# Head of two attention layers: keys of batch 1 made first, five maxima ahead on two bank pairs, far queries on GpSimd, fills moved

### Which function is being tuned?

```python
x = x + tanh(g_xattn[0]) * L0_xattn(layernorm(x), ctx, ctx, mask_BxSxS2)   # softmax(-QK/sqrt(8) + mask) V
x = x + tanh(g_ffn[0])   * L0_ffn(layernorm(x))                            # 8 experts, top 1
x = x + tanh(g_xattn[1]) * L1_xattn(layernorm(x), ctx, mask_SxS2)          # softmax((QK + mask)/sqrt(128)) V Wout
x = x + tanh(g_ffn[1])   * L1_ffn(layernorm(x))                            # 8 experts, top 2
```

### What was edited?

Keys first: `start` makes one key third (first layer) or two (second layer) of batch 1 in `wide[1]` before the maxima, and the rest between the maxima of batch 0. The three value thirds of batch 1 come after these, in `aux`: one before the turn of the first shift, one after the second maximum ahead, one after the fourth. The maxima ahead alternate between `ring` and `wide[1]`, and in the first layer the shift is turned before them. The split of the far queries moves from VectorE to GpSimd. In the first layer the fill of the second key buffer moves from GpSimd to ScalarE, and that of the third behind the far queries on GpSimd.

```diff
--- before.py
+++ after.py
@@ -196,7 +196,8 @@
             nc.vector.memset(ones_f[:, :], 1.0).then_inc(const, 1)
             nc.vector.memset(v_sb[:, :, :, :, 0:1], 1.0).then_inc(const, 1)
             nc.vector.memset(v_sb[:, :, :, :, 33:34], 1.0).then_inc(const, 1)
-            nc.vector.memset(wide[0][32:64, :, :], 0.0).then_inc(const, 1)
+            for i in range(2):
+                nc.vector.memset(wide[i][32:64, :, :], 0.0).then_inc(const, 1)
             nc.vector.memset(mx[:, :, :, :, :], 0.0).then_inc(const, 1)
             nc.vector.memset(ident_m[:, :, :], 0.0).then_inc(side_set, 1)
             nc.vector.memset(ones_q[:, 0, :].bitcast(F32), BF16_ONES).then_inc(const, 1)
@@ -212,7 +213,7 @@
                 .then_inc(zeroed, 1)
             pool.wait_ge(zeroed, 1)
 
-        CONST = 9
+        CONST = 10
 
 
 
@@ -553,6 +554,8 @@
             PIECES = 4
             differ = differs[L]
             KEYS_MADE, VALUES_MADE = (0, 0) if L == 0 else (1, 1)
+            UP_FRONT = 1 if L == 0 else 2
+            KEYS_AT = {4: 1, 6: 2} if L == 0 else {4: 2}
 
             def k_count(b, th=0):
                 return 3 * (b - KEYS_MADE) + th
@@ -610,7 +613,9 @@
                     i.then_inc(s["v_made"], 1)
 
             def ring_at(k):
-                return wide[0] if k < STEPS and k % 2 else ring
+                if k < STEPS:
+                    return (ring, wide[0])[k % 2]
+                return wide[1] if k < STEPS + AHEAD and (k - STEPS) % 2 else ring
 
             def max_scores(pe, b, n, masked):
 
@@ -623,8 +628,10 @@
                 if b == QB and n == 0:
                     pe.wait_ge(s["q_far_stacked"], 16 * TERMS)
                     pe.wait_ge(s["q_ones_far"], 32)
-                if k >= STEPS:
+                if k >= STEPS + AHEAD:
                     pe.wait_ge(s["ring_done"], k)
+                elif k == STEPS + 1:
+                    pe.wait_ge(s["k_f_ready"], k_count(1, UP_FRONT - 1) + 1)
                 elif k >= 2:
                     pe.wait_ge(s["ring_done"], k - 1)
                 cols = slice(TK * th, TK * th + TK)
@@ -660,7 +667,7 @@
                 if CH * b + c >= 2:
                     pe.wait_ge(s["exp_ready"], CH * b + c - 1)
                 elif c == 1:
-                    pe.wait_ge(s["v_copied"], v_count(2))
+                    pe.wait_ge(s["ring_done"], STEPS + AHEAD - 1)
                 if c == ROWS_AT + 2 and b + 1 < B:
                     pe.wait_ge(s["shift_copied"], b + 2)
                 if masked and c in (0, 3, 7):
@@ -799,29 +806,33 @@
             def pe_rounds(pe):
                 def start(masked):
                     pe.wait_ge(s["q_scaled"], 4 if L == 0 else 3)
-                    for f in range(2):
-                        if f == 0 and ctx_count(1):
-                            pe.wait_ge(s["ctx_in1"], ctx_count(1))
+                    for th in range(UP_FRONT):
                         for half in range(2):
-                            v_proj(pe, 1, f, half, wide[1][:, f, :], None)
+                            k_proj(pe, 1, th, half, wide[1][:, th, :], None)
                     if L == 0:
                         pe.wait_ge(s["v_copied"], 3)
                     pe.wait_ge(s["q_near_stacked"], 16 * TERMS)
                     pe.wait_ge(s["q_ones_near"], 32)
                     for n in range(STEPS):
                         max_scores(pe, 0, n, masked)
-                        if n in (4, 6, 8):
-                            th = n // 2 - 2
+                        if n in KEYS_AT:
+                            th = KEYS_AT[n]
                             for half in range(2):
-                                k_proj(pe, 1, th, half, aux,
-                                       (s["k_f_ready"], k_count(1, th)) if k_count(1, th) else None)
-                        if n == 10:
-                            for half in range(2):
-                                v_proj(pe, 1, 2, half, aux, (s["k_f_ready"], k_count(2)))
-                    max_scores(pe, 1, 0, masked)
+                                k_proj(pe, 1, th, half, aux, (s["k_f_ready"], k_count(1, th)))
+
+                    def values(f):
+                        for half in range(2):
+                            v_proj(pe, 1, f, half, aux,
+                                   (s["v_copied"], v_count(1, f)) if f else (s["k_f_ready"], k_count(2)))
+
+                    values(0)
+                    if L == 1:
+                        max_scores(pe, 1, 0, masked)
                     turn_shift(pe, 0, 0).then_inc(s["shift_turned"], 1)
-                    for n in range(1, AHEAD):
+                    for n in range(L, AHEAD):
                         max_scores(pe, 1, n, masked)
+                        if n in (1, 3):
+                            values((n + 1) // 2)
 
                 pe.wait_ge(s["flag_set"], 1)
                 seen = pe.value_load(flag[0:1, 0:1], min_val=0, max_val=1)
@@ -978,6 +989,17 @@
                 nc.vector.tensor_copy(part[1], rest).then_inc(s["q_mid_ready"], 1)
                 dve.wait_ge(s["q_mid_ready"], n)
                 nc.vector.tensor_tensor(part[2], rest, part[1], ALU.subtract).then_inc(s["q_lo_ready"], 1)
+
+            def pool_far_queries(pool):
+
+                f, rest = q_f[:, QA:NTOK], q_rest[:, QA:NTOK]
+                pool.wait_ge(s["q_hi_ready"], 3)
+                pool.wait_ge(s["q_scaled"], 4 if L == 0 else 3)
+                nc.gpsimd.tensor_tensor(rest, f, q_far[0], ALU.subtract).then_inc(s["q_rest_ready"], 1)
+                pool.wait_ge(s["q_rest_ready"], 2)
+                nc.gpsimd.tensor_copy(q_far[1], rest).then_inc(s["q_mid_ready"], 1)
+                pool.wait_ge(s["q_mid_ready"], 2)
+                nc.gpsimd.tensor_tensor(q_far[2], rest, q_far[1], ALU.subtract).then_inc(s["q_lo_ready"], 1)
 
             def dve_batch(dve, b):
                 for c in range(CH):
@@ -1173,13 +1195,14 @@
                                                 ALU.subtract).then_inc(s["k_lo_ready"], 1)
 
                     for b in range(KEYS_MADE, 2):
-                        if b == 1 and L == 0:
-                            pool.wait_ge(s["compare_reduced"], PIECES)
-                            for i in (1, 2):
-                                nc.gpsimd.memset(k_stack[:, i, :, :].rearrange("p h k -> p (h k)").bitcast(F32), BF16_ONES)\
-                                    .then_inc(s["filled"], 1)
                         for th in range(TH):
                             split(b, th)
+                    pool.wait_ge(s["shift_lo_ready"], 1)
+                    pool_far_queries(pool)
+                    if L == 0:
+                        pool.wait_ge(s["compare_reduced"], PIECES)
+                        nc.gpsimd.memset(k_stack[:, 2, :, :].rearrange("p h k -> p (h k)").bitcast(F32), BF16_ONES)\
+                            .then_inc(s["filled"], 1)
                     for b in range(B):
                         if b > 0:
                             pool_shift(pool, b)
@@ -1247,15 +1270,17 @@
                             act_v(act, 0, f, (aux, bank[0], bank[1])[f])
                         act.wait_ge(s["ones_kept"], 1)
                         stack_q_ones(act, slice(0, QA), s["q_ones_near"])
-                    for f in range(2):
-                        act_v(act, 1, f, wide[1][:, f, :])
+                    if L == 0:
+                        fill(1)
                     for th in range(TH):
-                        act_k(act, 1, th, aux)
-                    act_v(act, 1, 2, aux)
+                        act_k(act, 1, th, wide[1][:, th, :] if th < UP_FRONT else aux)
+                    act_v(act, 1, 0, aux)
                     nc.scalar.activation(warm[:, :], ones_f[:, 0:1], ACT.Exp)
                     act.wait_ge(s["shift_turned"], 1)
                     copy_shift(act, 0)
                     send_shift(act, 0)
+                    for f in (1, 2):
+                        act_v(act, 1, f, aux)
                     for b in range(B):
                         act_batch(act, b)
                     act_u(act, B - 1)
@@ -1337,7 +1362,6 @@
                     dve_first_parts(dve)
                     for n in range(AHEAD):
                         dve_max(dve, 1, n)
-                    dve_queries(dve, q_far, slice(QA, NTOK), 3, 2)
                     for b in range(B):
                         dve_batch(dve, b)
                     dve_head(dve)
```

### What did one profiled run look like?

One profiled execution on the slowest core, in us unless ns is written; L12 is line 12 of the kernel. 1 busy time (PEld: TensorE's weight loads), 2 busy tenths in 40 slices (PEclk: granted clock), 3 DMA queues, 4 the chain that ended last, 5 costly groups with the idle time before them and its releaser, 6 DMA issues. The chain is left out here.

```text
span 1065.8 us, 36132 instructions
## 1 busy us (share of the span) xinstructions
PE 958.7 (90%) x15724; PEld 605.5 (57%) x15724; DVE 641.7 (60%) x925; ACT 605.1 (57%) x868; POOL 384.0 (36%) x511
## 2 busy tenths in 40 slices
PE   4248999999999988899967699999999999969998
PEld 3124666666666666454434366666666666735554
DVE  5765666666666666354245666666666666534643
ACT  6025666667667667354323467766666666643543
POOL 2944544455445510021003255544555444000000
PEclk9567999999999999899996699999999999999999
DMA  9885666667666544334513655665456553112342
GB/s 231 184 230 146 181 182 193 173 175 195 186 176 183 162 120 110 107 114 135 151 48 103 176 153 131 161 155 142 119 143 157 145 144 90 44 30 85 102 135 84
DMA packets 123603, 151.34 MB, mean 142 GB/s; under 512 B 20688, under 2 KB 109593, under 8 KB 122994
## 3 DMA queue, kind: packets, MB, share of 16 engines
q1 hardware_dynamic: 121582, 148.35, 51.7%
q10 hardware_dynamic: 1236, 0.45, 0.2%
q0 software_dynamic: 624, 0.17, 0.2%
HBM read 71.32 MB, written 0.67 MB: 68 GB/s over the span
## 5 line engine op out<-in xcount | busy, mean ns | idle before, releaser
L914 DVE TENSOR_REDUCE mx<-ring 120x2 f32<-120x1000 f32 x372 | 446.2, 1199 | 234.3 <-PE ring L637 234.2
L893 ACT ACTIVATE e_sb<-wide 128x896 f32<-128x896 f32 (+1 forms) x384 | 351.9, 917 | 207.7 <-PE wide L671 176.5
L694 PE MATMUL bank<-e_sb,v_sb 128*32 128x168 f32 (+1 forms) x3072 | 191.3, 320 | 4.1 <-ACT e_sb L893 1.7
L637 PE MATMUL ring<-shared,q_all 64*56 64x500 bf16 x1488 | 154.4, 404 | 34.0 <-DVE mx L914 23.9
L671 PE MATMUL wide<-q_all,shared 64*128 64x56 bf16 x6144 | 152.6, 187 | 2.6 <-issue 1.5
L1715 DVE TENSOR_TENSOR u_all<-ffb,e_sb 128x448 f32<-128x448 f32 x128 | 77.2, 636 | 121.9 <-DMA e_sb<-gate_scratch 74.6
L595 PE MATMUL bank<-ctx_sb,w_k 128*128 128x250 f32 x364 | 132.1, 450 | 8.5 <-DMA ctx_sb<-in_ctx_t 6.0
L1167 POOL TENSOR_TENSOR k_f<-k_f,k_hi 128x500 f32<-128x500 f32 x93 | 108.7, 1169 | 67.5 <-ACT k_f L851 61.3
L671 PEld LDWEIGHTS wide<-q_all,shared 64*128 64x128 bf16 x6144 | 109.8, 96 | 35.9 <-issue 4.8
L606 PE MATMUL bank<-w_v,ctx_sb 128*128 128x128 f32 (+1 forms) x696 | 122.9, 300 | 1.4 <-ACT k_f L851 1.4
L1497 PE MATMUL wide<-u_all,w_sb 128*128 128x448 f32 x256 | 118.0, 548 | 3.7 <-DVE u_all L1715 3.7
(11 more groups left out here) (209 smaller groups left out, 745.5 us busy)
## 6 DMA issues: line engine op xcount, KB each, us to landing
shared<-k_hi SPq DMA_DIRECT2D x288, 125.0 KB, 3.1
shared<-k_mid SPq DMA_DIRECT2D x192, 125.0 KB, 3.0
ctx_sb<-in_ctx_t SPq DMA_DIRECT2D x31, 750.0 KB, 5.3
shared<-k_lo SPq DMA_DIRECT2D x96, 125.0 KB, 3.3
mask_sb<-in_mask SPq DMA_DIRECT2D x102, 109.4 KB
ffb<-in_fw SPq DMA_DIRECT2D x32, 256.0 KB, 3.7
w_sb<-in_fw SPq DMA_DIRECT2D x32, 256.0 KB, 2.7
e_sb<-gate_scratch SPq DMA_DIRECT2D x32, 224.0 KB, 3.5
```

What stands on the lines that cost most here:

```text
L637: m = nc.tensor.matmul(dst[64 * pp:64 * pp + S, h, 0:TK], q_all[side, 2 * i + pp, q0:q0 + S], k_stack[side, b % NK, 2 * i + pp, cols], sta ...
L694: nc.tensor.matmul(acc[32 * j:32 * j + 32, 0:3 * S], v_sb[0:keys(c), b % 2, c, j, 0:32], e_sb[0:keys(c), c % 3, 4 * S * j:4 * S * j + 3 * ...
L893: nc.scalar.activation(e_sb[0:keys(c), c % 3, :].rearrange("k (p h q) -> k p h q", h=2, q=S), wide[c % 2][0:keys(c), :, 0:4 * TR].rearrang ...
L914: nc.vector.tensor_reduce(out=mx[0:64 + S, b % 2, n // 4, n % 4, :], in_=ring_at(k)[0:64 + S, :, 0:TK], axis=AX, op=ALU.max).then_inc(s["r ...
```

### What were the times without the change?

| | before |
|---|---|
| median of 3 runs | 1069.36 us (1064.11 to 1070.03) |
| profiled execution, own time | 1067.62 us |
| its span | 1065.8 us |
| TensorE matmul busy | 958.7 us (90%) |
| VectorE busy | 641.7 us (60%) |
| ScalarE busy | 605.1 us (57%) |
| GpSimd busy | 384.0 us (36%) |

### Faster or slower?

The edit saved 0.99% of the run time.

With the change the kernel took 1057.51 us (median of 6 runs, 1053.99 to 1059.71), and the kernel before, now over 6 runs too, took 1065.5 us (1064.11 to 1070.03). The ratio is 0.9901, with a 95% interval from 0.9875 to 0.9927: faster by about 1%. The profiled execution took 1056.15 us, its span is 1054.4 us against 1065.8 us.

The account below looks back on a forecast made before the run. The prediction took TensorE and VectorE to take turns in each attention layer's head, neither full. Gains of 2.3 us (first layer) and 5.4 us (second) sum to 7.7 us: 1069.4 less 7.7 is 1061.7, predicted 1062 us, range 1055 to 1068.

Parts of the forecast that it names:

- the sum of 7.7 us: Heads of both attention layers together: the gain forecast to reach the kernel's end, 1069.4 less 7.7 is 1061.7 us.
- 5.4 us for the second: Head of the second layer: forecast gain from the twelve maxima, second bank pair and moved far queries, less the value thirds.
- First layer, 2.3 us: First layer's head, behind the stacked keys: 2.9 plus 2.2 less 1.9, some perhaps waiting for keys, counted as 2.3 us.
- TensorE is nearly full afterwards, so the sum should reach the end: Behind the first layer's head, after TensorE runs freely at 82.22 us: the 7.7 us saved should shorten the whole kernel.
- the twelve maxima, 2.2 us: Second layer, first twelve reductions on VectorE: 3.4 us lost to thirds between them; one key third stays, 2.2 us saved.
- the five maxima and the far queries: Second layer, behind the twelve maxima: refill waits and far queries leave VectorE's way, value thirds give some back; 2.9 plus 2.2 less 1.9.
- The second bank pair: Five maxima ahead: with two pairs, four VectorE waits of 0.73 us for TensorE's refill go, 2.9 us.
- The value thirds between them: Five maxima ahead: two value thirds now stand between them and give back perhaps 1.9 us.
- The move of the far queries: Second layer, behind the five maxima: far queries hold VectorE 596.35 to 598.55 us; on idle GpSimd, 2.2 us more saved.
- the way to slower: Both heads: moved projections break TensorE's run, clock stays 0.57 another 20 us, 8.6 us each, 1079 us; slower had chance 0.10.

### Why was the prediction wrong in one path and in its sizes, and right in its direction?

The main cause: the kernel is faster, 1057.51 us against 1065.5 us (ratio 0.9901, 0.9875 to 0.9927), because the head of the second layer is shorter, 53.76 us from the mask flag to the second batch's shift where it took 62.21 us (55.33 and 55.89 us in two other executions with the same second layer, so 6.3 to 8.45 us less). The first layer's head, changed in the same way, gains 0.6 us of 63.42 us. With the change in the second layer alone the kernel still took 0.992 of the time before, and that head was 6.9 us shorter.

**The total.** The prediction was 1062 us, 7.4 us below the 1069.36 us that three runs had shown. The time lies in its range of 1055 to 1068 us, but the gain is about 1.0% where 0.7% was forecast, and that it came so near is luck: two errors of opposite sign hide in the sum of 7.7 us, which had 2.3 us for the first layer, where 0.6 us came, and 5.4 us for the second, where 6.3 to 8.45 us came. The starting point had also moved: over six runs the kernel before had a median of 1065.5 us, so that 1062 us meant only 0.3% of that.

**First layer, 2.3 us: wrong.** The step that failed is "TensorE is nearly full afterwards, so the sum should reach the end". The lead did arise: 3.1 us at the copy of the first shift (66.90 us against 70.03 us), 6.9 us at the eighth chunk (88.28 us against 95.22 us). It was lost in one wait. The next thing TensorE needs from outside is the stacked keys of batch 2, and the first of these were issued on the sync queue at 92.05 us, against 91.87 us before. Ahead of them in the queue stand 13 small loads of weights for later stages, issued from 82.65 us to 90.44 us; the far queries ahead of these were issued by 80.97 us, and the queue no longer waited for them, as it had for 2.5 us before. From 60 to 99 us it waited for nothing, so that it was full with its own issuing and could not follow the lead. TensorE waited 9.97 us for the keys where it had waited 2.48 us. With these loads issued one behind each batch, the wait was 2.51 us and the first layer's head took 55.94 us, 6.85 us less. The wait of 2.48 us stood in the trace of the kernel before and could have been read there: a later wait for a transfer that does not come earlier takes back what comes early to it.

The Trainium skill, "DMA: Bandwidth & Descriptors", section "Queues, rings and completion order", says that each DMA engine consumes the descriptors of a queue in ring order. The rows here show the step ahead of that, the order of issue: the sync engine issued the keys behind the loads, at 92.05 us, though ScalarE had made the first of them by 78.84 us. No row shows in which order the DMA engines took the descriptors.

**Second layer, the twelve maxima, 2.2 us: right.** They take 14.50 us against 16.77 us, 2.27 us less, and 14.50 or 14.51 us in all five executions with this order of the second layer.

**Second layer, the start: left out.** The first maximum came 12.43 us behind the flag instead of 13.50 us, 1.07 us that the sum did not have. Two key thirds stand ahead of it where two value thirds had stood, and took 1.96 us instead of 3.65 us; but that is the clock, 1.00 on average from 9.0 to 12.5 us behind the flag where it had been 0.53. With the change in the second layer only it was 0.50 there, the two key thirds took 3.70 us, and the first maximum came after 13.09 us. What remains at the low clock, 0.4 us, is close to the 0.47 us for which TensorE had waited before for the stacked near queries; no run shows that they are the same.

**Second layer, the five maxima and the far queries, 2.9 plus 2.2 less 1.9, so 3.2 us: too high by 0.4 to 0.8 us in sum, and off in its parts.** From the end of the twelve to the end of the sixth maximum of batch 1 it took 10.64 us against 13.40 us, 2.76 us less (10.58 and 11.03 us in the two other executions with the same second layer). The parts:

- The second bank pair, forecast at 2.9 us: the five reductions ahead took 7.43 us from the first start to the last end, and 10.19 us with one bank pair again and all else left, so it gives 2.76 us.
- The value thirds between them, forecast at 1.9 us: with one bank pair and the thirds it took 10.19 us, with one pair and no thirds, in the kernel before, 8.94 us, so they give back 1.25 us.
- The move of the far queries, forecast at 2.2 us: they held VectorE for 2.12 us between the fifth and the sixth maximum. With them on GpSimd VectorE stood idle there for 0.85, 1.23 and 1.68 us in three executions, so that 0.4 to 1.3 us came. With the queries on VectorE again the whole stretch took 10.99 us, within the 10.58 to 11.03 us of the three.

The step that failed in the last part is that nothing else would hold the sixth maximum. It comes behind the first scores in TensorE's order, and these wait for the first shift to land: until 35.60, 35.61 and 36.14 us behind the flag with the queries on GpSimd, and until 35.47 us with them on VectorE. The shift's transfer was sent off at 583.08 us, and the DMA engines were busy all of the 10 us before 587.37 us (a share of 1.05). Before, the shift was sent at 588.17 us and the scores came at 595.12 us, behind the five maxima, so that this wait was hidden. The refill of the bank pair, which the queries had hidden, is a part of the idle time too: in the first layer, where the shift had long landed, VectorE stood idle there for 0.51 us.

**Second layer, the clock: a term that was missing.** The prediction had it only as the way to slower: 0.57 over 20 us, to stay so for longer. It went the other way. Before, TensorE was at 1.00 (2.4 GHz) from about 582 us, fell to 0.50 (1.2 GHz) at about 589 us, at the second of the five maxima ahead, and stayed there until about 606 us, with 4.88 us busy of the 10 us from 590.07 us. After, it was at 0.50 from about 567 us and at 1.00 from about 587 us, behind 9.25 us busy of the 10 us from 577.37 us, and it did not fall again in this head. From the sixth maximum to the second shift the kernel took 16.19 us instead of 18.54 us, 2.35 us less, and all of it lies in two rounds of TensorE's work: from the seventh to the ninth maximum of batch 1 it took 3.81 us (590.99 to 594.80 us) where it had taken 6.16 us (599.80 to 605.96 us), with a matmul group of 0.40 us where it was 0.62 us. This is the least certain part: the same second layer took 17.16 us there with the change in that layer only, and 17.92 us with the late loads of the first spread, at a clock that rose later. Between 0.6 and 2.35 us of the gain lie here; why the rise comes at another moment in another execution stays open.

The Trainium skill, "TensorE: Matmul & The Clock Gate", Part 1, section "What's actually happening", calls the number of slow matmuls ahead of the rise "run-variable". The clock of this case varied in the same way: over the same 10 us behind the flag the same second layer ran at a mean clock of 1.00, 0.83 and 0.66 in three executions.

**What is not shown.** Between the two heads the whole change's execution was 2.2 us shorter, 448.54 us against 450.77 us. Six executions with the same order of work there (but for the spread loads of one) range from 448.5 to 456.8 us, so it is not counted as an effect.

### What carries over to other kernels?

Follow a gain from where it arises to the next thing that comes from outside, a transfer above all, and ask whether that comes earlier too: 6.9 us of lead ended in one wait, because a queue that issues in program order had 13 loads that nothing needed yet ahead of the keys that TensorE waited for. Where an engine fills one buffer and another empties it, a second buffer is worth the refill wait of each step (0.73 us here, 1.36 us where other work stands between). Where a step is taken out of one engine's way, look for what will be last next: of 2.2 us at most 1.3 us came, because another transfer was awaited there. And where an engine's idle gaps are closed, price its clock as well, as a range, since it need not rise at the same moment twice.

### What was not expected of the hardware?

- The issuing can bound a queue, with little left to move: 13 loads of 3.5 to 64 KB took 7.8 us to issue on the sync queue, 0.32 to 1.55 us each, while in the slices from 88.1 to 92.5 us only 3 to 46 GB/s were moved.
- The same subtraction of 128x672 elements in the split of the far queries took 1.45 us on GpSimd and 0.85 us on VectorE.
- The fill of 128x6000 elements took 5.19 us on ScalarE and 5.10 us on GpSimd.
